# The tail of a head loop, the place of a transposition, and the number of unread products in a perceiver block

### What does this kernel compute?

```python
x = x + xattn(ctx_1024, _layernorm(x), mask, g1, b1, g2, b2, Wq, Wkv, Wout)
x = x + attn(_layernorm(x), ...)
x = x + ffn(_layernorm(x), ...)

# xattn:
xn = layer_norm(ctx, g1, b1); ln_lat = layer_norm(latents, g2, b2)
q = ln_lat @ Wq
k, v = split(concat([xn, ln_lat]) @ Wkv)
weight = softmax(where(mask, q k^T / sqrt(64), neg))    # 16 heads of 64
return (weight @ v) @ Wout
```

### Which lines change?

The last step (q = 15) is divided otherwise: VectorE scales its probabilities instead of GpSimd, and ScalarE copies its turned probabilities out of PSUM instead of VectorE. In the short path, the turning of the first normalized tile (turn_z(0, 0)) moves into the branch, ahead of the second output projection; in the full path it moves into the branch behind both projections. At the start, 8 unread products stand instead of 11 behind the first six: two ahead of the turning of the gain and bias rows, three ahead of the turning of the latents, three ahead of the queries.

```diff
@@ GpSimd, short_path
-                for q in range(STEPS):
+                for q in range(STEPS - 1):
                     b = q // QUADS
                     for j in range(2):
                         pool.wait_ge(recip_ready, 2 * q + j + 1)
@@ TensorE, start
             last.then_inc(window_ready, 1)
+            spin(2)
             pe.wait_ge(ld_cols2, 64)
             pe.transpose(bank[PRO_BANK[G_COL]][:, 0:4 * DT], gb_rows[:], ident[0:4 * DT, 0:4 * DT]).then_inc(pro_done, 1)
-            spin(7)
+            spin(3)
             pe.wait_ge(z_lat_ready, 1)
...
-            spin(4)
+            spin(3)
             pe.wait_ge(pro_act, G_LAT + 1)
             pe.wait_ge(lat_half, 1)
@@ TensorE, turn_z now defined ahead of short_path; its body is unchanged
+            def turn_z(k, tt):
+
+                pe.wait_ge(z_ready, TT * k + tt + 1)
+                wait(pe, zt_act, TT * k + tt)
+                for d in range(DT):
+                    last = pe.transpose(z_bank[:, d * P:(d + 1) * P], z_sb[:, tt, d * P:(d + 1) * P], ident[:])
+                last.then_inc(zt_done, 1)
@@ TensorE, end of short_path
                 turn_probs(STEPS - 1)
                 attend(STEPS - 2)
                 attend(STEPS - 1)
+                pe.wait_ge(attn_ready, B - 1)
+                turn_z(0, 0)
                 pe.wait_ge(attn_ready, B)
                 output_projection(1)
@@ TensorE, behind the branch
-            turn_z(0, 0)
             pe.wait_ge(ld_awo, 16)
@@ ScalarE, end of short_path
+                act.wait_ge(pv_done, STEPS - 2)
+                for j in range(2):
+                    act.wait_ge(t_done, 2 * (STEPS - 1) + j + 1)
+                    act.activation(pT[:, (STEPS - 1) % 2, j, :, :], bank[2 + j][:, 0:WIDE].rearrange("p (k n) -> p k n", n=P),
+                                   ACT.Copy).then_inc(t_evac, 1)
                 read_attended(B - 1)
@@ VectorE, inverse_sums(q)
                         dve.reciprocal(rrec[:, j:j + 1], rsum[:, n:n + 1]).then_inc(recip_ready, 1)
+                        if q == STEPS - 1:
+                            here = p_sb[:, q // QUADS % 2, j, data_cols(q // QUADS)]
+                            dve.wait_ge(recip_ready, 2 * q + j + 1)
+                            dve.tensor_scalar(here, here, rrec[:, j:j + 1], None, ALU.mult).then_inc(p_scaled, 1)
@@ VectorE, end of short_path
-                read_turned(STEPS - 1)
```

### What did one profiled run look like?

The page is one execution under the profiler, slowest core; times in us unless marked ns, Lnnn a source line. Parts: engine busy times, 40 slices in busy tenths (PEclk is TensorE's granted clock), DMA queues, the critical chain, the costliest instruction groups (busy, mean ns, idle before and its releaser), DMA issues.

```text
span 252.5 us, 5204 instructions
## 1 busy us (share of the span) xinstructions
PE 240.8 (95%) x1954; PEld 207.3 (82%) x1954; DVE 139.0 (55%) x371; ACT 108.6 (43%) x247; POOL 58.5 (23%) x88
## 2 busy tenths in 40 slices
PE   6999999999999999999789599999999999999994
PEld 5989876787887787778555597999999999999992
DVE  3497655546444454653137995222447865776551
ACT  1358741343232323250050103576646657766760
POOL 2447545333443333333030001511000000000000
PEclk9999999999999999999999999999999999999999
DMA  5975000000000000049251413360055869766401
GB/s 155 337 263 180 0 1 3 3 0 3 0 3 0 4 0 3 0 106 293 114 169 8 160 32 134 122 213 1 3 169 174 281 224 314 215 246 221 154 4 44
DMA packets 20862, 27.50 MB, mean 109 GB/s; under 512 B 5464, under 2 KB 16480, under 8 KB 20832
## 3 DMA queue, kind: packets, MB, share of 16 engines
q1 hardware_dynamic: 20624, 27.02, 32.5%
q10 hardware_dynamic: 208, 0.09, 0.1%
HBM read 26.84 MB, written 0.26 MB: 107 GB/s over the span
## 4 chain that ended last, share of the span: by engine, by line
PE 88%; DVE 6%; issue 3%; DMA 1%; ACTq 0%; POOL 0%; DVEq 0%; ACT 0%
PE bank L702 12%; PE bank L711 11%; PE bank L1068 10%; PE bank L1118 8%; PE bank L740 5%; PE bank L761 5%; PE bank L726 4%; PE bank L1011 3%; PE bank L1038 3%; DVE kv L1726 3%; PE bank L1000 3%; PE bank L1018 3%; PE bank L1045 3%; PE bank L652 3%; PE bank L1099 3%
## 5 line engine op out<-in xcount | busy, mean ns | idle before, releaser
L564 POOL TENSOR_SCALAR p_sb<-p_sb,rrec 128x320 f32<-128x320 f32 x32 | 34.4, 1087 | 51.9 <-DVE rrec L1557 51.9
L1246 ACT ACTIVATE p_sb<-s_sb,nmax_s 128x320 f32<-128x320 f32 x32 | 17.7, 555 | 39.9 <-DVE nmax_s L1543 39.9
L1068 PE MATMUL bank<-xg,eW 128*128 128x128 f32 x224 | 26.3, 275 | 0.0
L1068 PEld LDWEIGHTS bank<-xg,eW 128*128 128x128 f32 x224 | 25.6, 192 | 0.3 <-DVE spread L1822 0.3
L1402 ACT ACTIVATE hT<-bank,vec_cols 128x128 f32<-128x128 f32 x56 | 18.4, 364 | 14.7 <-PE bank L1068 13.1
L1568 DVE COPY v_ctx<-bank 128x512 f32<-128x512 f32 x16 | 11.1, 692 | 22.8 <-PE bank L711 22.8
L1543 DVE CUSTOM_DVE_ANT_0 s_sb<-bank,neg_mask 128x320 f32<-128x320 f32 x32 | 14.4, 489 | 10.4 <-PE bank L726 10.3
L1842 DVE TENSOR_TENSOR eW_low<-eW,eW_high 128x2048 fp32r<-128x2048 f32 x7 | 16.0, 2292 | 6.0 <-ACT eW_high L1410 5.5
L1550 DVE COPY pT<-bank 128x384 f32<-128x384 f32 x32 | 16.3, 551 | 3.1 <-PE bank L740 3.1
L702 PE MATMUL bank<-xT_high,Wk_high 128*128 128x256 f32 x80 | 17.7, 302 | 0.0
L740 PEld LDWEIGHTS bank<-ident,p_sb 128*128 128x128 f32 x96 | 10.3, 140 | 7.5 <-issue 7.4
(11 more groups left out here) (219 smaller groups left out, 495.9 us busy)
## 6 DMA issues: line engine op xcount, KB each, us to landing
eW<-in_L_ffn_W SPq DMA_DIRECT2D x16, 1024.0 KB, 5.3
aW<-in_L_attn_W SPq DMA_DIRECT2D x2, 1024.0 KB, 6.9
Wq<-in_L_xattn_Wq SPq DMA_DIRECT2D x2, 512.0 KB, 6.3
Wk<-in_L_xattn_Wkv SPq DMA_DIRECT2D x2, 512.0 KB, 7.3
keys<-in_ctx SPq DMA_DIRECT2D x4, 256.0 KB, 3.3
Wv<-in_L_xattn_Wkv SPq DMA_DIRECT2D x1, 1024.0 KB, 6.9
Wout<-in_L_xattn_Wout SPq DMA_DIRECT2D x1, 1024.0 KB, 7.0
aWV<-in_L_attn_W_V SPq DMA_DIRECT2D x2, 512.0 KB, 4.7
```

Of the source, the lines that this page charges most:

```text
L564: pool.tensor_scalar(here, here, rrec[:, j:j + 1], None, ALU.mult).then_inc(p_scaled, 1)
L1068: last = pe.matmul(bank[f % 4][:, 0:tokens], eW1[k][:, d, f * P:(f + 1) * P], tokens_in[:, d, :], start=(d == 0), stop=(d == DT - 1))
L1246: act.activation(p_sb[:, b % 2, j, data_cols(b)], s_sb[:, j, :], ACT.Exp, bias=nmax_s[:, j:j + 1], scale=-1.0, accum_out=rsum[:, n:n + 1]) ...
```

### How long did it take before?

| what | value |
|---|---|
| median of 3 runs | 252.15 us (250.3 to 254.04) |
| the profiled execution's own time | 254.22 us |
| its span | 252.5 us |
| TensorE (PE) busy | 240.8 us, 95% |
| VectorE (DVE) busy | 139.0 us, 55% |
| ScalarE (ACT) busy | 108.6 us, 43% |
| GpSimd (POOL) busy | 58.5 us, 23% |
| chain that ended last | PE 88%, DVE 6%, issue 3% |
| mean granted TensorE clock | 1.00 of full speed |

### What was expected?

TensorE, holding 88% of the chain that ended last, was taken to bound the kernel. With 1.8 us won at the start and zero at the heads' end, 252.15 - 1.8 gave about 250.3 us, 8 times in 10 between 248.0 and 252.6.

### What happened to the run time?

New time over old: 1.0077, so slower.

The changed kernel takes 254.33 us (median of 20 runs, 252.63 to 256.07) against 252.42 us before (20 runs, 250.3 to 255.7): the ratio is 1.0077, 95% interval 1.0054 to 1.0100. It is slower by 0.8%, where 250.3 us had been forecast. Ratios are taken over executions in the fast state alone, medians over all. The profiled execution took 254.91 us, its span is 253.2 us, its mean granted clock 0.984.

A forecast was written before the change was run, and what follows sets the result against it.

The forecast's parts named there:

- 1.8 us won at the start: Start: fewer unread products free TensorE 1.4 us sooner, one product less behind the latents gives 0.37 more; about 1.8 us.
- zero for the tail: End of the heads: VectorE leaving the branch sooner and the earlier turn are worth 0.6 us at most, counted as zero.
- TensorE now waits for that before the second projection: turn to 123.5, projection (3.45) to 127.0 ... I count zero: End of the heads: turned weights follow at 127.0 us, against 127.63 before; 0.6 us at most, counted as zero.
- The wait before the change, 1.79 us, as something to be saved: End of the heads: VectorE, 4.57 us idle after its last copy, leaves sooner, so the turn can begin at 123.1 us.
- As everything behind it is TensorE's own work, about 1.8 us should last: Start: the time won ahead of the queries, about 1.8 us, carries through to the kernel's end.
- the price of 0.47 us for an unread product: Start: at 0.47 us for each unread product, TensorE is free at about 7.65 us instead of 9.08.
- TensorE's own exit ... now lies bare. I count zero.: End of the heads: TensorE's exit, hidden so far under its wait for the tile, shows; the 0.6 us counts as zero.
- The other side: Queries at the start: clock falls to 1.2 GHz, doubling their 6.91 us, about 257.3 us; chance 0.04 slower by over 2%.

### Why was the prediction wrong?

The main cause of the loss is the place of the turn. With the first tile's turn ahead of the second half's projection, TensorE ran them in the order in which they are written and stood 2.41 us for VectorE's tile, with a projection at hand whose input ScalarE had ready at 119.52 us. In the traced execution it then ran most of that projection at half clock: 5.14 us instead of 3.46. With the turn alone put back behind the branch, the kernel took 251.99 us (ratio to the kernel before 0.9984, 0.9943 to 1.0024) instead of 254.33 (1.0077, 1.0054 to 1.0100). With the tail of the change alone, start as before, it took 254.37 us (1.0061, 1.0019 to 1.0103), and 252.03 us (0.9974, 0.9934 to 1.0013) when in that tail the turn stayed behind the branch. So the loss is in the tail, and there in the place of the turn. The forecast was a sum of two terms, 1.8 us won at the start and zero for the tail, and both failed.

- **"TensorE now waits for that before the second projection: turn to 123.5, projection (3.45) to 127.0 ... I count zero".** This is the step that failed in the tail. The wait was seen, and the turned weights began at 126.83 us, close to the 127.0 foretold, but by luck: the forecast did not set the start's gain against it, and with the start 1.9 us ahead they should by this step have begun near 125.1. The term that was mis-sized is the projection: 5.14 us, not 3.45. With 8 unread products in that wait, the projection took 3.46 us and the kernel 253.12 us (ratio 1.0007, 0.9972 to 1.0041). TensorE's granted clock was 1.00 up to 122.0 us, through the idle stretch and 0.3 us into the projection, and then 0.50, the 1.2 GHz level. The Trainium skill, "TensorE: Matmul & The Clock Gate" (Part 1: The HAM clock gate), calls the throttled clock the default state, which activity releases; the trace agrees, with 0.02 us busy of 2.40 ahead of the fall.
- **The clock is not the whole loss.** Eight of twenty executions of the changed kernel have a mean granted clock of 0.983 to 0.987, as the traced one (0.984). But four at 1.00 have spans of 250.9 to 251.4 us, where four at 1.00 with the turn put back have 248.2 to 249.7. Where the clock did not fall, the late begin of the projection (121.69 us against 119.33 with the turn put back) is what the traces offer; how the median's loss divides between the two is not shown.
- **The wait before the change, 1.79 us, as something to be saved.** It came behind the projection, and is real in the one trace that the forecast read, where VectorE stood 4.57 us after its last copy and the turned weights began at 127.63 us. In a second trace of the kernel before, VectorE stood 2.50 us, the tile was ready before the projection ended, and the turned weights began at 125.61. So the part of the change that was meant to help had less to win than the first trace showed: VectorE leaving sooner, with turn and start as before, measured those 252.03 us, a gain that is not resolved.
- **"As everything behind it is TensorE's own work, about 1.8 us should last".** This is the step that failed in the start. With fewer unread products alone, the kernel took 252.89 us, ratio 1.0020 (0.9987 to 1.0054), so no gain of that size lasted. Two things stand against it in the traces. First, not everything behind is TensorE's own work: the first tile hangs on VectorE. With the start alone changed VectorE ended its last copy at 117.96 us and stood 4.52 us; in the second trace of before it ended at 119.36 and stood 2.50. The turned weights began at 125.54 and 125.61 us, the same place, from first projections that were 1.4 us apart. Second, the price of 0.47 us for an unread product is not that of every execution: in one of four traces with all 11 products in place, the seven took 2.11 us instead of 3.3, and the queries began at 8.81 us, as early as with 8. The other three began late, at 10.78 to 11.43 us, so this alone does not account for the missing gain; how often each of the two happens is not known.
- **"TensorE's own exit ... now lies bare. I count zero."** Behind the half-clock projection no exit shows at all: the turned weights follow at once. Where the first tile's turn stands behind the branch, TensorE stands between projection and turn: 1.52 us with the turn put back, 0.77 us with VectorE leaving sooner alone.
- **The other side was named as a lower clock, but in the queries at the start.** There the granted clock read 1.00 in every trace. It fell after stretches in which TensorE stood idle, 2.41 us ahead of the second projection and 2.79 us ahead of the running key sums.

### What carries over to other kernels?

Before an instruction that waits is put ahead of one that does not, on an engine that runs them as written, as TensorE did here, compare when its input is ready with when the other could begin: here the tile came at 121.15 us, and the projection could have begun at 119.6. Price an idle stretch of TensorE together with the work behind it; in the trace here 2.41 us of waiting cost 1.7 us more in the clock. That is a risk and not a fixed price: ahead of the running key sums TensorE stood idle 2.8 us in every one of the eight traces, and the sums took 5.3 to 5.5 us, with the clock at 0.50, in five of them, and 3.84 us at 1.00 in three. And take a wait of a few microseconds as a gain only after it has been seen in more than one trace: two traces of the same kernel had 4.57 and 2.50 us in the same place.

### What did the runs show of the hardware that was not expected?

Where an engine leaves the long branch it stands for some time in which the profile names no releaser: 2.50 to 4.92 us on VectorE, and on TensorE 0.41 to 1.52 us in the three traces where the turn stands behind the branch and no wait hides it, but at most 0.12 us where the turned weights follow the branch at once. That this is the exit is read from its place. The Trainium skill, "Runtime: NRT & Kernel Launch" (Instruction fetch mechanics), says that a taken branch to a target outside the pages at hand forces a fetch by DMA before execution goes on. That would agree with VectorE's times: the long ones began while weights streamed (4.52 us in the kernel with the start alone changed, with 418 GB/s from 118 to 119 us), the one of 2.50 us as they ended (303 GB/s from 119 to 120 us, then 45). No run varied the stream alone, so this is a reading and not shown.

At the start, the four unread products ahead of the queries took 0.28 to 0.37 us each in the three traces with a late start and 0.22 (8 records in 0.89 us) in the early one, while the granted clock reads 1.00 in all four: that column alone does not tell the rate at which TensorE runs there.
